# Twenty-four tiles a pass and five down products: an expert loop beside its scatter

## The chip, the cores and the metric

The kernel runs on one core of a Trainium2 chip. The metric is the device time of one execution in microseconds, lower is better. The core's engines run at the same time and wait for each other through semaphores: TensorE (PE; its weight loads are shown as PEld), VectorE (DVE), ScalarE (ACT), GpSimd (POOL) and SyncE (SP), which here only issues transfers. Transfers run on 16 DMA engines that all issuers share.

## The reference

Two layers over 16 sequences of 256 positions, 256 wide, each half of a layer followed by `layernorm(x + f(x))`: a time-mix recurrence, a mixture of experts, grouped attention with a distance bias, and a gated network with a Walsh-Hadamard transform. The change lies in the mixture of experts:

```python
probs = softmax(h @ router_w.T); top_vals, top_idx = top_k(probs, 4)   # 16 experts
comb = ...                                   # weight of each token for each expert
g = einsum('nh,ehi->eni', h, w_gate); u = einsum('nh,ehi->eni', h, w_up)
y = einsum('eni,eih->enh', silu(g) * u, w_down)          # i: 176 wide
routed = einsum('enh,ne->nh', y, comb)
```

Each of the 4096 tokens uses four experts. The hidden width of an expert is 176 = 128 + 48.

## The kernel before

The stages follow one another: time mix, router, shared expert, expert loop, attention, network. Products are made in 16-bit halves: a value is split into a high half and the rest, and `split_matmul` makes three products for each block of rows (hi by hi, lo by hi, hi by lo), the weights' halves being `moe_hi` and `moe_lo`.

The shared-expert stage scatters every token's row into slots in DRAM, sorted by expert, so that each tile of 128 slots belongs to one expert. The expert loop (`expert_stage`) goes through the 144 tiles, `BODY` = 12 of them a pass, in a loop of 12 passes on each engine (on VectorE and GpSimd the first pass stands alone ahead of it). What one tile needs, by engine:

- SP loads its 128 rows (L1230) into a ring of six, as soon as the tile six before is turned and weighed. At the head of each pass it also loads a twelfth of layer 1's weights (`prep.load`, L1442), after GpSimd has split the piece before.
- TensorE turns the rows (`turn_x`, L1257, four products), multiplies by the gate and up weights of the tile's expert (`gate_up`, six products, L113 to L115), turns the hidden values (`turn_hidden`, L1275, two transposes) and multiplies them by the down weights (`multiply_down`, six products of 256 columns: two blocks of 128 rows, the second with 48 of its rows in use). In one step it does `turn_x(n + 3)`, `gate_up(n + 2)`, `turn_hidden(n + 1)` and `multiply_down(n)`. The expert's number comes from `k.expert` through a register load, one per tile ahead of `turn_x` and two at each pass's start.
- ScalarE: `silu` (L1348), the copy of the turned rows (`ex_xt`, L1342), the high half of the hidden values (`ex_hhi`, L1353).
- VectorE: three small operations for the tile's weights and token numbers (L1378, L1381, L1383), the weighted product `hid` (L1390), the low half (`ex_hlo`, L1396), and the copy of the result into `y`, a ring of `YRING` = 4 tiles (`keep`, L1403).
- GpSimd adds `y` to the tokens' rows in DRAM with an indirect, accumulating DMA (L1323). Tiles alternate between two accumulators (`ACCS` = 2), and after the seventh tile of a pass GpSimd splits the loaded piece of layer 1's weights (L1448, L1450).

The waits that tie the scatters to the rest, from GpSimd and from VectorE (`hold` waits and then counts up):

```python
hold(pool, y_done.sem, y_done.after(n), add_waits)
hold(pool, added[s % ACCS], additions(i, s) - 16, add_waits)      # the addition two tiles before has landed
...
wait(dve, down_done, n)
dve.wait_ge(added[s % ACCS], additions(i, s) - 16 * (YRING // ACCS))   # the addition four tiles before
```

The attention stage begins by reading both accumulators from DRAM.

Of the kernel before, what the change touches and what calls it, by code (L numbers as in the profile page):

```python
# [13 lines left out]
ALU = mybir.AluOpType  # L14
# [38 lines left out]

META = 1 + 2 * E
ROW = H + META
BODY = 12
SLOT_TILES = -(-((TOK * TOPK + (P - 1) * E) // P) // BODY) * BODY
LOADS_AHEAD = 6
ACCS = 2
# [1115 lines left out]
def expert_stage(nc, k):  # L1175
# [8 lines left out]

    ITERS = SLOT_TILES // BODY
    RING, YRING = LOADS_AHEAD, 4
    assert BODY % RING == 0 and BODY % YRING == 0 and SLOT_TILES % BODY == 0

    with ExitStack() as ctx:
        def sb(name, shape, dt=F32):  # L1190
# [2 lines left out]
        def sem(name):  # L1193
# [7 lines left out]
        sil = sb("sil", [P, 2, I_MOE])  # L1201
        hid = sb("hid", [P, 2, EXPERT_BLOCKS * P])
        hhi = sb("hhi", [P, 2, EXPERT_BLOCKS * P], F16)
        hlo = sb("hlo", [P, 2, EXPERT_BLOCKS * P], F16)
        y = sb("y", [P, YRING, H])
        picked, weight = sb("picked", [P, 2, E]), sb("weight", [P, BODY])
        token = sb("token", [P, BODY], I32)
# [3 lines left out]
        x_turned, x_copied, up_done, sil_done, hid_done, turned, h_hi, h_lo, down_done, y_done, masked, weighed = (  # L1211
            Count(sem(n)) for n in ("x_turned", "x_copied", "up_done", "sil_done", "hid_done", "turned",
                                    "h_hi", "h_lo", "down_done", "y_done", "masked", "weighed"))
        prep = Layer1Split(nc, ctx, k, ITERS)
        block = ctx.enter_context(nc.Block())

        def wait(eng, count, n):
# [9 lines left out]
        @block.sync  # L1227
        def _(sp):
            def load(n, r):
                sp.dma_start(rows[:, r, :], k.d_slots[bass.ds(n * P, P)]).then_inc(loaded[r], 16)  # L1230

            for r in range(RING):
                load(r, r)
            with sp.Fori(0, ITERS) as i:
                for s in range(BODY):
                    n, r = i * BODY + s, s % RING
                    if s == 0:
                        prep.load(sp, i)
                    wait(sp, x_turned, n)
                    wait(sp, weighed, n)  # L1240
                    load(n + RING, r)
            for r in range(RING):
                sp.wait_ge(loaded[r], 16 * (SLOT_TILES // RING + 1))

        @block.tensor
        def _(pe):
# [32 lines left out]
            def multiply_down(n, par, expert):  # L1279
                wait(pe, h_lo, n)  # L1280
                wait(pe, y_done, n - 2)
                for b in range(EXPERT_BLOCKS):
                    cols = bass.ds(expert * (EXPERT_BLOCKS * H) + C_GU + b * H, H)
                    last = split_matmul(nc, ps[:, 6 + par, 0:H],
                                        [a[:, par, b * P:(b + 1) * P] for a in (hhi, hlo)],
                                        [w[:, cols] for w in (k.moe_hi, k.moe_lo)], b == 0,
                                        b == EXPERT_BLOCKS - 1)
                last.then_inc(down_done.sem, 1)

            for c in (x_turned, up_done, turned, down_done):  # L1290
# [9 lines left out]
            with pe.Fori(0, ITERS) as i:  # L1300
                experts = list(load_experts(i * BODY, 2))
                for s in range(BODY):
                    n = i * BODY + s
                    experts += load_experts(n + 2, 1)
                    turn_x(n + 3, (s + 3) % RING, arrival(i, s + 3), (s + 3) % 2)
                    gate_up(n + 2, s % 2, experts[s + 2])
                    turn_hidden(n + 1, (s + 1) % 2)
                    multiply_down(n, s % 2, experts[s])

        @block.gpsimd  # L1310
        def _(pool):
            nc.gpsimd.memset(hid[:, :, I_MOE:], 0.0)
            nc.gpsimd.tensor_copy(ident[:, :], k.ident[:, :]).then_inc(prepared, 1)
            prep.start(pool)

            def body(i, first=False):
                for s in range(BODY):
                    n = i * BODY + s
                    hold(pool, y_done.sem, y_done.after(n), add_waits)
                    if not (first and s < ACCS):  # L1320

                        hold(pool, added[s % ACCS], additions(i, s) - 16, add_waits)
                    nc.gpsimd.indirect_dma_start(k.d_acc[s % ACCS],  # L1323
                                                 bass.IndirectOffsetOnAxis(token[:, s:s + 1], 0),
                                                 y[:, s % YRING, :], None, compute_op=ALU.add)\
                        .then_inc(added[s % ACCS], 16)
                    if s == BODY // 2:
                        prep.split(pool, i)

            body(0, first=True)  # L1330
            with pool.Fori(1, ITERS) as i:
                body(i)
            for c in range(ACCS):
                pool.wait_ge(added[c], 16 * SLOT_TILES // ACCS)
                pool.sem_inc(add_waits, 1)
# [36 lines left out]
        def _(dve):  # L1372
# [13 lines left out]
            def hidden(n, par, s):  # L1386
# [2 lines left out]
                wait(dve, weighed, n)  # L1389
                nc.vector.scalar_tensor_tensor(out=hid[:, par, 0:I_MOE], in0=sil[:, par, :],  # L1390
                                               scalar=weight[:, s:s + 1], in1=ps[:, 2 + par, I_MOE:2 * I_MOE],
                                               op0=ALU.mult, op1=ALU.mult).then_inc(hid_done.sem, 1)

            def split_lo(n, par):
                wait(dve, h_hi, n)
                nc.vector.tensor_tensor(hlo[:, par, :], ps[:, 4 + par, 0:EXPERT_BLOCKS * P], hhi[:, par, :],  # L1396
                                        ALU.subtract).then_inc(h_lo.sem, 1)

            def keep(n, i, s, first):
                wait(dve, down_done, n)  # L1400
# [979 lines left out]
```

## Time and profile before

| | |
|---|---|
| median of three runs | 1783.16 us (1780.18 to 1783.25) |
| the profiled execution | 1785.59 us |
| its span in the trace | 1783.8 us |
| mean granted clock of TensorE | 0.912 |
| busy: PE, PEld, DVE, ACT, POOL | 1425.9, 927.5, 1112.1, 775.9, 847.5 us |
| expert loop: first to last scatter | 624.67 to 991.15 us |

Times within the trace count from the span's start. The span is what the instructions cover; the execution's own time is a little longer. Busy shares over the whole span mix stages with different limits, so the expert loop has to be read by itself. In the trace, `<-` after an idle time names what ended it; "issue" stands for idle time in which the engine waited for nothing that the profile shows. A granted clock of 1.00 is TensorE's 2.4 GHz; at the other level, 1.2 GHz, it is half.

### The profile page before, as it was taken

How to read it: one execution, taken by the hardware profiler on the slowest of the kernel's cores; microseconds unless marked ns; L12 is line 12 of the kernel's file. 1: busy time of each engine (PE TensorE's matmuls, PEld its weight loads, DVE VectorE, ACT ScalarE, POOL GpSimd, SP SyncE). 2: the span in 40 equal slices, each digit the busy share in tenths (PEclk: the TensorE clock that was granted, in tenths of full speed). 3: DMA queues.
4: the chain of work that ended last, by engine and by line, in shares of the span. 5: the costliest groups of instructions: out<-in, count | busy, mean ns of one | idle time of the engine just before them, and what ended most of it. 6: DMA issues, size and time to landing. Idle time of an engine off the chain costs nothing. (4 is left out here: it accounts for less than half of the span.)

```text
span 1783.8 us, 36815 instructions
## 1 busy us (share of the span) xinstructions
PE 1425.9 (80%) x10449; PEld 927.5 (52%) x10451; DVE 1112.1 (62%) x2613; ACT 775.9 (43%) x1562; POOL 847.5 (48%) x742
## 2 busy tenths in 40 slices
PE   3667572449999888998989168888899896999997
PEld 1333231427777666666666145555565563566564
DVE  3888985575565455565656367767666665454554
ACT  2656652324444344444444235454544442343443
POOL 2455462425556366666766327757567664000000
PEclk9878786569999999999999589989899997999999
DMA  6344543003223366666666510010000000000000
GB/s 209 125 134 143 166 127 126 1 17 111 104 104 110 114 115 122 115 122 117 119 113 119 150 55 1 2 48 1 2 1 2 1 1 1 1 24 12 12 24 24
DMA packets 94782, 129.19 MB, mean 72 GB/s; under 512 B 10480, under 2 KB 78320, under 8 KB 94320
## 3 DMA queue, kind: packets, MB, share of 16 engines
q1 hardware_dynamic: 67824, 90.29, 16.4%
q0 software_dynamic: 26880, 37.83, 12.0%
q8 instruction: 52, 0.85, 0.2%
q14 instruction: 26, 0.21, 0.0%
HBM read 55.23 MB, written 72.85 MB: 72 GB/s over the span
## 5 line engine op out<-in xcount | busy, mean ns | idle before, releaser
L1647 POOL TENSOR_TENSOR moe_lo<-moe_lo,moe_hi 128x512 f32<-128x512 f32 x192 | 249.2, 1314 | 170.8 <-ACT moe_lo L1842 169.2
L1323 POOL DMA_INDIRECT acc<-ex_y,ex_token x144 | 223.9, 1555 | 132.3 <-DVE ex_y L1403 72.3
L1842 ACT ACTIVATE moe_lo<-ps 128x512 f32<-128x512 f32 x192 | 114.5, 597 | 163.4 <-PE ps L1758 161.2
L1893 DVE TENSOR_REDUCE at_top<-ps 128x2 f32<-128x512 f32 (+1 forms) x204 | 130.5, 680 | 68.4 <-PE ps L1712 66.3
L1000 POOL DMA_INDIRECT slots<-sh_rows,sh_slot x128 | 124.3, 971 | 96.4 <-DVE sh_slot L1126 64.9
L1348 ACT ACTIVATE ex_sil<-ps 128x176 f32<-128x176 f32 x146 | 46.4, 318 | 211.1 <-PE ps L115 207.2
L1753 PE MATMUL ps<-at_q,moe_hi 128*128 128x512 f16 x384 | 117.7, 389 | 18.1 <-ACT moe_lo L1842 9.1
L113 PE MATMUL ps<-tm_xhi,l_hi 128*128 128x512 f16 x192 | 79.3, 413 | 65.9 <-POOL tm_xlo L299 65.9
L2084 POOL COPY ff_xc<-x 128x1024 f32 x9 | 10.3, 1140 | 219.1 <-PE ps L2097 209.9
L1390 DVE SCALAR_TENSOR_TENSOR ex_hid<-ex_sil,ex_weight,ps 128x176 f32<-128x176 f32 x146 | 58.0, 397 | 89.7 <-ACT ex_sil L1348 89.6
L113 PE MATMUL ps<-ff_xhi,l_hi 128*128 128x512 f16 x256 | 97.9, 382 | 2.4 <-DVE ff_xlo L2178 2.4
L114 PE MATMUL ps<-ff_xhi,l_lo 128*128 128x512 f16 x256 | 97.8, 382 | 0.0
L115 PE MATMUL ps<-ff_xlo,l_hi 128*128 128x512 f16 x256 | 97.8, 382 | 0.0
L113 PE MATMUL ps<-moe_hi,ex_xt 128*128 x292 | 93.9, 321 | 0.4 <-ACT ex_xt L1342 0.3
L1396 DVE TENSOR_TENSOR ex_hlo<-ps,ex_hhi 128x256 f16<-128x256 f32 x145 | 61.6, 425 | 52.0 <-ACT ex_hhi L1353 51.2
L2213 DVE TENSOR_TENSOR moe_lo<-moe_hi,ps 128x512 f32<-128x512 f32 x64 | 43.7, 683 | 79.9 <-ACT moe_hi L2157 79.9
L115 PE MATMUL ps<-moe_lo,ex_xt 128*128 x292 | 93.0, 318 | 0.0
L114 PE MATMUL ps<-moe_hi,ex_xt 128*128 x292 | 92.8, 318 | 0.0
L1143 DVE SCALAR_TENSOR_TENSOR sh_hid<-sh_sil,gate,ps 128x176 f32<-128x176 f32 x128 | 50.6, 395 | 63.8 <-ACT sh_sil L1092 61.4
L1342 ACT ACTIVATE ex_xt<-ps 128x512 f16<-128x512 f32 x147 | 86.9, 592 | 7.2 <-PE ps L1257 7.0
L1257 PE MATMUL ps<-ex_ident,ex_rows 128*128 128x128 f16 x588 | 57.8, 222 | 39.3 <-issue 21.7
L1758 PEld LDWEIGHTS ps<-at_shift,moe_hi 128*128 128x128 bf16 x768 | 60.5, 100 | 53.4 <-issue 9.7
(301 smaller groups left out, 4426.8 us busy)
## 6 DMA issues: line engine op xcount, KB each, us to landing
ex_rows<-slots SPq DMA_DIRECT2D x150, 144.5 KB
slots<-x SPq DMA_DIRECT2D x72, 289.0 KB, 4.2
tm_wraw<-in_moe SPq DMA_DIRECT2D x64, 186.0 KB, 2.4
moe_lo<-acc SPq DMA_DIRECT2D x8, 1024.0 KB, 6.8
acc<-x SPq DMA_DIRECT2D x34, 128.0 KB, 3.6
x<-in_x SPq DMA_DIRECT2D x4, 1024.0 KB, 11.1
acc<-x SPq DMA_DIRECT2D x8, 512.0 KB, 4.9
out<-x SPq DMA_DIRECT2D x8, 512.0 KB, 2.9
```

The costliest lines, as they stand in the source:

```text
L113: nc.tensor.matmul(out, stationary[0], moving[0], start=first, stop=False, skip_group_check=True)
L114: nc.tensor.matmul(out, stationary[1], moving[0], start=False, stop=False, skip_group_check=True)
L115: return nc.tensor.matmul(out, stationary[0], moving[1], start=False, stop=last, skip_group_check=True)
L1000: nc.gpsimd.indirect_dma_start(k.d_slots, bass.IndirectOffsetOnAxis(slot[:, u, j:j + 1], 0), rows[:, u, :], None).then_inc(scattered[q], 16)
L1323: nc.gpsimd.indirect_dma_start(k.d_acc[s % ACCS], bass.IndirectOffsetOnAxis(token[:, s:s + 1], 0), y[:, s % YRING, :], None, compute_op=AL ...
L1342: nc.scalar.activation(xt[:, par, :, :, :].rearrange("p a m t -> p (a m t)"), ps[:, par, :], ACT.Copy).then_inc(x_copied.sem, 1)
L1396: nc.vector.tensor_tensor(hlo[:, par, :], ps[:, 4 + par, 0:EXPERT_BLOCKS * P], hhi[:, par, :], ALU.subtract).then_inc(h_lo.sem, 1)
L1647: nc.gpsimd.tensor_tensor(pr[:, v % RING_P, :], ex[:, v % RING_E, :], bias[:, g, t - kt, :, :].rearrange("p r n -> p (r n)"), ALU.mult)\
L1753: nc.tensor.matmul(out.rearrange("p (r n) -> p r n", r=REP), keys[e][:, g, kt * P:(kt + 1) * P], q[:, :, t * P:(t + 1) * P], start=e == 0, ...
L1758: last = nc.tensor.matmul(out[:, r * P:(r + 1) * P], pick[:, g, r, :], shift_[:, par, t * P:(t + 1) * P], start=False, stop=r == REP - 1, ...
L1842: nc.scalar.activation(ex[:, v % RING_E, :], ps[:, 3 + v % 2, :], ACT.Exp, scale=SCALE)\
L1893: nc.vector.tensor_reduce(top[:, t, g, r0:r0 + heads], ps[:, 1 + u % 2, :].rearrange("p (r n) -> p r n", r=heads), AX_X, ALU.max).then_inc ...
```

## The change

Three things at once. The loop's passes become 24 tiles long, so there are six of them; layer 1's weights still come in twelve pieces, two a pass (`PREPS`). The experts' numbers are loaded four at a time (`AHEAD`). And the down product of a tile takes five products instead of six: the second block uses only 48 of its 128 rows, so the hidden values of those 48 are written a second time, to columns 192 to 239, and their transposes come out on rows 64 to 111. `hhi` holds the high halves on rows 0 to 47; on rows 64 to 127 VectorE overwrites the high halves with the low ones. The weights of the block stand twice as well, on rows 0 to 47 and 64 to 111. One product by `moe_hi` and one by `moe_lo` then take both halves at once.

```diff
-BODY = 12
+BODY = 24
+REST = I_MOE - P
...
+    PREPS, AHEAD = 2, 4
...
-        hlo = sb("hlo", [P, 2, EXPERT_BLOCKS * P], F16)
+        hlo = sb("hlo", [P, 2, P], F16)
...
-        prep = Layer1Split(nc, ctx, k, ITERS)
+        prep = Layer1Split(nc, ctx, k, PREPS * ITERS)
...
-                    if s == 0:
-                        prep.load(sp, i)
+                    if s % (BODY // PREPS) == 0:
+                        prep.load(sp, i * PREPS + s // (BODY // PREPS))
...
-                for b in range(EXPERT_BLOCKS):
-                    cols = bass.ds(expert * (EXPERT_BLOCKS * H) + C_GU + b * H, H)
-                    last = split_matmul(nc, ps[:, 6 + par, 0:H],
-                                        [a[:, par, b * P:(b + 1) * P] for a in (hhi, hlo)],
-                                        [w[:, cols] for w in (k.moe_hi, k.moe_lo)], b == 0,
-                                        b == EXPERT_BLOCKS - 1)
+                out = ps[:, 6 + par, 0:H]
+                cols, rest = (bass.ds(expert * (EXPERT_BLOCKS * H) + C_GU + b * H, H) for b in range(2))
+                split_matmul(nc, out, [a[:, par, 0:P] for a in (hhi, hlo)],
+                             [w[:, cols] for w in (k.moe_hi, k.moe_lo)], True, False)
+                for w in (k.moe_hi, k.moe_lo):
+                    last = nc.tensor.matmul(out, hhi[:, par, P:2 * P], w[:, rest], start=False, stop=w is k.moe_lo,
+                                            skip_group_check=True)
...
-                    experts += load_experts(n + 2, 1)
+                    if s % AHEAD == 0:
+                        experts += load_experts(n + 2, AHEAD)
...
-            nc.gpsimd.memset(hid[:, :, I_MOE:], 0.0)
+            nc.gpsimd.memset(hid[:, :, P + REST:P + P // 2], 0.0)
+            nc.gpsimd.memset(hid[:, :, P + P // 2 + REST:], 0.0)
...
-                    if s == BODY // 2:
-                        prep.split(pool, i)
+                    if s % (BODY // PREPS) == BODY // PREPS // 2:
+                        prep.split(pool, i * PREPS + s // (BODY // PREPS))
...
+                                               op0=ALU.mult, op1=ALU.mult)
+                again = P + P // 2
+                nc.vector.scalar_tensor_tensor(out=hid[:, par, again:again + REST], in0=sil[:, par, P:],
+                                               scalar=weight[:, s:s + 1], in1=ps[:, 2 + par, I_MOE + P:2 * I_MOE],
                                                op0=ALU.mult, op1=ALU.mult).then_inc(hid_done.sem, 1)
...
-                nc.vector.tensor_tensor(hlo[:, par, :], ps[:, 4 + par, 0:EXPERT_BLOCKS * P], hhi[:, par, :],
-                                        ALU.subtract).then_inc(h_lo.sem, 1)
+                nc.vector.tensor_tensor(hlo[:, par, :], ps[:, 4 + par, 0:P], hhi[:, par, 0:P], ALU.subtract)
+                low = hhi[P // 2:, par, P:2 * P]
+                nc.vector.tensor_tensor(low, ps[P // 2:, 4 + par, P:2 * P], low, ALU.subtract).then_inc(h_lo.sem, 1)
...
+    again = P + P // 2
+    down[:, again:again + REST] = a[F + "w_down"][:, P:]
```

## Rows read from the trace of the kernel before

**Rows 1.** Busy times, one pass: length, PE, PEld, DVE, ACT, POOL, clock, DMA share.

```profile
840.15:870.56 30.41, 27.61 (x213) 19.39 (x211) 17.42 (x68) 12.85 (x36) 20.54 (x14) 0.94 0.69 119
```

**Rows 2.** Timeline: copies of VectorE (the 37th, 61st, 144th) and their scatters.

```profile
718.13 0.41 DVE L1403 COPY ex_y<-ps 128x256 f32<-128x256 f32 x1
719.44 1.55 POOL L1323 DMA_INDIRECT acc<-ex_y,ex_token  x1 [0.60 <-issue]
...
777.27 0.41 DVE L1403 COPY ex_y<-ps 128x256 f32<-128x256 f32 x1
779.40 1.55 POOL L1323 DMA_INDIRECT acc<-ex_y,ex_token  x1 [1.94 <-issue]
...
985.91 0.42 DVE L1403 COPY ex_y<-ps 128x256 f32<-128x256 f32 x1 [0.93 <-DMA acc<-ex_y,ex_token]
...
991.15 1.55 POOL L1323 DMA_INDIRECT acc<-ex_y,ex_token  x1 [1.02 <-DMA acc<-ex_y,ex_token]
```

**Rows 3.** Timeline of GpSimd, later in the loop: the scatters.

```profile
838.29 1.56 POOL L1323 DMA_INDIRECT acc<-ex_y,ex_token  x1 [1.21 <-DMA acc<-ex_y,ex_token]
840.15 1.56 POOL L1323 DMA_INDIRECT acc<-ex_y,ex_token  x1 [0.30 <-issue]
842.85 1.56 POOL L1323 DMA_INDIRECT acc<-ex_y,ex_token  x1 [1.14 <-DMA acc<-ex_y,ex_token]
...
852.05 1.56 POOL L1323 DMA_INDIRECT acc<-ex_y,ex_token  x1 [1.15 <-DVE ex_y L1403]
...
857.67 1.57 POOL L1323 DMA_INDIRECT acc<-ex_y,ex_token  x1 [0.16 <-issue]
...
863.49 1.55 POOL L1323 DMA_INDIRECT acc<-ex_y,ex_token  x1 [2.39 <-DVE ex_y L1403]
```

**Rows 4.** The tile `ex_y`: who waited for its instructions, and the scatters' landing.

```profile
  DVE ex_y L1403: 4.5, 5
...
DMA to landing us min/median/max: 3.6/3.8/5.2
```

**Rows 5.** L1323 alone, twelve issues a stretch: length, busy (count), granted clock, DMA.

```profile
...
779.40:810.06 30.66, 18.67 (x13) 1.00 0.65 119
810.06:840.15 30.09, 18.68 (x13) 1.00 0.72 121
840.15:870.56 30.41, 18.67 (x12) 0.94 0.69 119
870.56:901.24 30.68, 18.63 (x12) 0.94 0.69 118
901.24:933.65 32.41, 18.68 (x12) 0.95 0.65 112
933.65:964.51 30.86, 18.70 (x12) 1.00 0.69 122
964.51:991.15 26.64, 17.12 (x12) 0.94 0.61 90
sum 366.48, POOL 222.35; mean POOL 18.53
```

**Rows 6.** Timeline of TensorE: a pass's first step, and two down products.

```profile
833.85 0.39 PE L1257 MATMUL ps<-ex_ident,ex_rows 128*128 128x128 f16 x4 [1.78 <-issue]
...
837.57 0.27 PE L113 MATMUL ps<-moe_hi,ex_hhi 128*128 x1
837.68 0.27 PE L114 MATMUL ps<-moe_hi,ex_hlo 128*128 x1
```

**Rows 7.** Groups of instructions, TensorE's first of each tile: busy, mean | idle before.

```profile
L1257 PE MATMUL ps<-ex_ident,ex_rows 128*128 128x128 f16 x588 | 57.8, 222 | 39.3 <-issue 21.7
```

**Rows 8.** Groups of instructions by shape, VectorE: busy, mean ns | idle before.

```profile
L1390 DVE SCALAR_TENSOR_TENSOR ex_hid<-ex_sil,ex_weight,ps 128x176 f32<-128x176 f32 x146 | 58.0, 397 | 89.7 <-ACT ex_sil L1348 89.6
L1396 DVE TENSOR_TENSOR ex_hlo<-ps,ex_hhi 128x256 f16<-128x256 f32 x145 | 61.6, 425 | 52.0 <-ACT ex_hhi L1353 51.2
L1378 DVE SCALAR_TENSOR_TENSOR ex_picked<-ex_rows,own 128x16 f32<-128x16 f32 x147 | 36.3, 247 | 6.8 <-DMA ex_rows<-slots 5.2 <-issue 1.4
```

More of the change, by code:

```diff
@@ L1186, in expert_stage @@
     RING, YRING = LOADS_AHEAD, 4
-    assert BODY % RING == 0 and BODY % YRING == 0 and SLOT_TILES % BODY == 0
+    PREPS, AHEAD = 2, 4
+    assert BODY % RING == 0 and BODY % YRING == 0 and SLOT_TILES % BODY == 0 and BODY % AHEAD == 0
     with ExitStack() as ctx:
```

## The prediction

> **What bounds the kernel now.** The change touches only the expert loop, 144 tiles, so I read that stretch. The chain that ended last doesn't help: it is followed back only to 1508 us, long after the loop. First view: the busy time of each engine in one pass of twelve tiles [rows 1]. TensorE is busy 27.61 of 30.41 us and GpSimd 20.54, so at first sight TensorE is the limit. The second view says otherwise. Each tile ends with a VectorE copy into `y` (L1403) and GpSimd's accumulating scatter of it (L1323), 144 of each, so the n-th copy and the n-th issue belong together. Early in the loop an issue follows its copy in about 1.3 us (718.13 to 719.44): GpSimd is waiting for tiles. From the 61st pair on it never does so again: all 84 pairs stand 1.8 to 7.4 us apart, the first of them 2.13 (777.27 to 779.40), the last 5.24 (985.91 to 991.15), and that last copy itself had to wait 0.93 us for an addition to free its slot of `y` [rows 2]. So for the last 84 tiles the scatters, not TensorE, set the pace, and TensorE is held back by them when the ring of four `y` tiles is full.
>
> Why the scatters are slow is in the third view [rows 3]. An issue occupies GpSimd 1.56 us and the next can follow 1.86 us after it began (838.29, 840.15). But two tiles share an accumulator, and an issue waits until the addition two before it has landed: 838.29 to 842.85 is 4.56 us a pair, 2.28 a tile. The landing itself takes 3.8 us from the issue in the middle case [rows 4]; the rest is the wait's end and the next start. Once in twelve tiles GpSimd also splits a piece of layer 1's weights: the pair around it takes 5.62 (852.05 to 857.67). SP, which had been waiting for the split, then loads the next piece, and the pair beside that transfer takes 5.82 (857.67 to 863.49). A pass at its best is thus 4 x 4.56 + 5.62 + 5.82 = 29.68 us. Passes with the backlog, from 779.40 to 964.51, took 30.66, 30.09, 30.41, 30.68, 32.41 and 30.86, mean 30.85; the last eleven tiles, with no piece left to load, 26.64 [rows 5]. From first to last issue it is 366.48 us.
>
> **TensorE's part of the change: real, and hidden.** Five down products replace six. Their starts are 0.11 us apart [rows 6], so 144 x 0.11 = 15.8 us of TensorE go. The loop's turn costs it 1.78 us (before 833.85) and in all 21.7 us of "issue" over twelve turns; with 24 tiles a pass half of them go, 10.9 us [rows 6, 7]. Loading four numbers at once leaves one load in four; what one costs no row shows alone. Its bounds are nothing, if TensorE's queue covers it, and the 39.3 - 21.7 = 17.6 us of other idle time before the same instruction [rows 7]. I take nothing, since it changes nothing: TensorE is relieved by 26.7 to 44.3 us, but 11 passes of the scatter chain can't be shorter than 29.68 us each. What hides the relief is that chain; were its cover gone, all of it would count.
>
> **VectorE's part: dearer, with room.** A second `scalar_tensor_tensor` of 128x48 lies between 0.247 us (16 columns) and 0.397 us (176); on the line through both, (397 - 247)/160 = 0.94 ns a column, it is 0.28 [rows 8]. `split_lo` of 128x256, 0.425 us, becomes a 128x128 and a 64x128. Each is at least half of it and at most all of it; by the same slope 0.305, so the two add 0.185, between 0 and 0.425. Together 0.46 us more a tile (0.25 to 0.82), 12 x 0.46 = 5.6 a pass, on 17.42 busy in 30.41 [rows 1]. Even at the upper end it is 27.3 us. The new product goes into the 0.36 us (52.0 us over 145) that VectorE waits for ScalarE's `hhi` anyway [rows 8]. Behind it on VectorE stand `split_lo`, the copy and the next tile's weights, and for those wait TensorE, GpSimd and, through the weights, SP's row loads. Later by under 0.5 us a tile, none falls behind a chain of 2.5 us a tile that has a backlog of up to four tiles. I cost this part at nothing; without the backlog it would be up to 0.46 us a tile, less what the `hhi` wait covers.
>
> **What is moved or split in form only.** The weight pieces keep their number (12 of 544 columns), their place (issue before every twelfth tile, split after its seventh) and their order on SP: the load still stands ahead of the row load of its tile, waits for GpSimd's previous split, and holds up the row loads behind it, for which TensorE waits once its six rows are used. Row loads, additions and their bytes are the same. The second clearing of `hid` precedes the first rows' arrival. These come to nothing.
>
> **The sum.** What remains to gain is GpSimd's time waiting for copies in the first sixty tiles. With a TensorE that needs 26.7 us less, the backlog should form in the first pass and stay. The loop is then 11 passes with backlog and the last eleven tiles. I take 30.41 for a pass: it is a measured pass with both parts of its extra cost, without the long 32.41, and half as many turns of TensorE's loop should disturb the landings a little less than the mean shows. 11 x 30.41 + 26.64 = 361.2 us, against 366.5: 5.3 us less. The bounds: the mean pass, 11 x 30.85 + 26.64 = 366.0, gain 0.5; the best pass seen, 30.09, gain 8.9; the ideal 29.68, gain 13.4. The rest of the program starts from the last landed addition and moves with it. The profiled execution took 1785.59 us, 1.8 of it outside its span of 1783.8, so 1780.3 after. The three runs have their median at 1783.16, 2.4 lower, so the forecast for runs is 1777.9 us.
>
> **Rivals.** *A: TensorE still sets the pace*, and the relief counts in full: 1783.2 - 26.7 = 1756.5, or less if the loads count. For it speaks the busy share of 0.91 [rows 1]; against it that a pair would have to beat 4.56 us, which additions 3.8 us from landing don't allow [rows 3, 4]. *B: the backlog is no faster than what it replaces.* The six passes average 30.85, all eleven full ones (366.48 - 26.64)/11 = 30.89; then the gain is 0.5 us, 1782.7. For it speaks that the slowest pass, 32.41, is one with backlog; against it that the best, 30.09, is too [rows 5]. A pass over 30.57 us gains less than 0.2%. *C, the other sign: fuller rings make SP's bursts worse.* The later GpSimd splits, the longer SP stands before its weight load, and the more row loads follow it at once, into the next additions. If one more pair in each pass took 5.82 instead of 4.56, a pass would be 30.41 + 1.26 = 31.67 and the loop 375.0, 8.5 us more: 1791.7. It decides from 31.2 us a pass. One backlog pass of six was that long [rows 5]. *D, also slower: TensorE's clock.* Waiting more, TensorE may be granted less. Passes from 840.15 to 933.65 already show a granted clock of 0.94 and 0.95, that is, an eighth to a tenth of the time at 1.2 instead of 2.4 GHz [rows 5]. Of 27.61 us busy in a pass, about 1.8 is that; less 12 x 0.11, some 24.5 us remain at full clock, with 0.9 us of loop turn. With a share f of the time at the lower level a pass needs 24.5/(1 - f/2) + 0.9, which passes 30.41 from f = 0.34; at f = 0.4 it is 31.5, and the loop 373.1, 6.6 us more, 1789.8. The Trainium skill (TensorE: Matmul & The Clock Gate, "Part 1: The HAM clock gate") has the lower clock as the default and the higher one granted only while TensorE is kept busy; by that rule the waits on a full ring would be what brings D about. The trace agrees as far as 0.94 in three such passes, and 1.00 in others, goes.
>
> **How the numbers follow.** About 0.2%, 3.6 us, is what runs of this kernel can tell from no change; the three runs spread 3.1. Forecast (29.7 to 30.57 us a pass) 0.50, A 0.04, B (30.57 to 31.2) 0.37, C 0.06, D 0.03. So faster 0.54, same 0.37, slower 0.09. The range runs from the ideal pass, 1783.2 - 13.4 = 1769.8, to B's end, 1783.2 - 0.5 plus about 2 for the runs' own spread, 1785. Below 1769.8 lies A, above 1785 C and D, and some of B: under 0.2 together. The forecast's own range is 1769.8 to 1779.6.
>
> **What would show it.** Right: GpSimd's issues stand over 1.8 us behind their copies from the first or second pass on; passes measure 30.1 to 30.6 us; copies wait for additions many times instead of five [rows 4]; TensorE shows about 27 us less busy and turn time but more idle time; the loop's end is 3 to 9 us earlier, the stages behind it unchanged. Wrong: issues that again follow copies in 1.3 us (TensorE or VectorE sets the pace), pairs longer than 4.6 us away from the weight pieces (C), or a granted clock well under 0.9 in the loop (D).

## The result and the profile after

The changed kernel takes 1811.24 us (1810.65 to 1812.12, four runs), the kernel before on the same chip 1782.52 (1780.18 to 1783.25, four runs): a ratio of 1.0164, 95% interval 1.0146 to 1.0181. It is slower by 1.6%, beyond the upper end of the range. The profiled execution took 1810.65 us, its span is 1808.7, 24.9 more than before; TensorE's mean granted clock is 0.910 (0.912).

First view: the same windows of twelve scatters as in [rows 5] (length, GpSimd's busy time and count, granted clock, DMA share, GB/s).

```profile
657.28:691.10 33.82, 18.62 (x13) 0.95 0.66 112
691.10:722.53 31.43, 18.65 (x12) 1.00 0.65 113
722.53:757.20 34.67, 18.63 (x12) 0.90 0.63 108
...
985.21:1014.10 28.89, 17.12 (x11) 0.94 0.57 91
sum 389.39, POOL 222.33; mean POOL 18.53
```

From first to last scatter it is 389.39 us instead of 366.48, so 22.9 of the 24.9 us are lost inside the loop. The eleven full passes average (389.39 - 28.89)/11 = 32.77 us, against 30.89. Of the three shown in a row, the middle one holds no turn of the 24-tile loop (31.43), the other two do (33.82, 34.67); even without a turn it is longer than most passes before.

Second view: TensorE's timeline, the first product of each tile (L1259) and the last of the tile before (L1289); then one turn of the loop.

```profile
701.29 0.39 PE L1259 MATMUL ps<-ex_ident,ex_rows 128*128 128x128 f16 x4
703.34 0.39 PE L1259 MATMUL ps<-ex_ident,ex_rows 128*128 128x128 f16 x4
...
705.29 0.27 PE L1289 MATMUL ps<-moe_lo,ex_hhi 128*128 x1
707.73 0.38 PE L1259 MATMUL ps<-ex_ident,ex_rows 128*128 128x128 f16 x4 [2.17 <-issue]
...
717.98 0.38 PE L1259 MATMUL ps<-ex_ident,ex_rows 128*128 128x128 f16 x4 [1.92 <-issue]
...
752.43 0.39 PE L1259 MATMUL ps<-ex_ident,ex_rows 128*128 128x128 f16 x4 [3.67 <-issue]
...
755.09 0.63 PE L1259 MATMUL ps<-ex_ident,ex_rows 128*128 128x128 f16 x4
...
757.96 0.39 PE L1259 MATMUL ps<-ex_ident,ex_rows 128*128 128x128 f16 x4
```

Tiles stand 2.05 us apart, faster than any tile before (its starts are 2.34 apart in the middle case). But ahead of every fourth tile TensorE stands still for about 2.1 us, and its own rows name nothing that it waits for: that is where the four expert numbers are read. Four tiles take 10.25 us (707.73 to 717.98), twelve 30.8; the scatters' best was 4 x 4.56 + 5.62 + 5.82 = 29.68. At the loop's turn, where two more numbers are read, the stop is 3.67 us, and the next two tiles take 2.66 and 2.87, part of it at the lower clock.

The group of instructions shows the same as a sum, to set beside [rows 7]:

```profile
L1259 PE MATMUL ps<-ex_ident,ex_rows 128*128 128x128 f16 x588 | 59.2, 225 | 88.1 <-issue 83.1
```

The list of TensorE's waits within the loop (in total, times, longest) counts 35 such stops, where before had 12 (21.0 us).

```profile
PE ps L1259 <- issue: 80.7, 35, 3.9
```

The trace does hold the cause, though not among the busy rows. Asked for the tile `expert`, it gives the register loads of TensorE's sequencer, which works through the engine's instruction stream (PEldq; count, then ns min/median/max, first and last start). Within the loop, before and then after:

```profile
L1249 PEldq TENSOR_LOAD <-expert x153: 297/307/702, 624.4 to 981.3; - x153
...
L1251 PEldq TENSOR_LOAD <-expert x40: 546/1138/1318, 629.1 to 998.9; - x40
```

One number took 0.31 us to load in the middle case, four take 1.14. All that the sequencer does on the line of the load at the stop ahead of 707.73:

```profile
L1251 PEldq FUSED_REGOPS  x5: 42/146/151, 705.0 to 707.3; - x5
L1251 PEldq SEQ_ASSERT  x4: 18/18/18, 706.7 to 707.5; - x4
L1251 PEldq TENSOR_LOAD <-expert x1: 1295/1295/1295, 705.1 to 705.1; - x1
```

The load runs from 705.1 to 706.4. Then each of the four values is tested, a register operation and an assertion, one about every 0.27 us until 707.5. The last product ahead of the stop begins at 705.29, only 0.2 us after the load, so little of this is covered.

Third view: the timeline of a copy and its scatter just after a stop, to compare with [rows 2].

```profile
700.43 0.42 DVE L1413 COPY ex_y<-ps 128x256 f32<-128x256 f32 x1
701.81 1.55 POOL L1328 DMA_INDIRECT acc<-ex_y,ex_token  x1 [2.38 <-DVE ex_y L1413]
```

Who waited for instructions on the tile `ex_y`, as in [rows 4] (us, times); VectorE's own line is gone:

```profile
  POOL acc L1328: 124.9, 72
```

The scatter follows its copy in 1.38 us: GpSimd waits for tiles again, all through the loop (62 of 144 lags from a copy to its issue are under 1.5 us, before 34). No copy waits for an addition any more, where five did. Issues still do, 39 of them for 45.0 us in all, since three tiles of four come 2.05 us apart, faster than the scatters' 2.28; but over four tiles TensorE is the slower one. So the limit has moved from the scatters to TensorE (e7 tests this), although TensorE has less to do: it is busy 1407.3 us instead of 1425.9.

VectorE's new operations cost what was forecast (groups by shape, as in [rows 8]):

```profile
L1399 DVE SCALAR_TENSOR_TENSOR ex_hid<-ex_sil,ex_weight,ps 128x48 f32<-128x48 f32 x146 | 37.6, 258 | 0.0
L1405 DVE TENSOR_TENSOR ex_hlo<-ps,ex_hhi 128x128 f16<-128x128 f32 x145 | 42.3, 292 | 9.6 <-ACT ex_hhi L1358 8.5 <-issue 0.2
L1407 DVE TENSOR_TENSOR ex_hhi<-ps,ex_hhi 64x128 f16<-64x128 f32 x145 | 42.7, 294 | 1.9
```

258 + 292 + 294 - 425 = 419 ns a tile, against an estimate of 460.

### The profile page after: what moved, and what is told of

Read it like the earlier page. It is cut to its first block and busy times, and to the rows that moved or that the text cites. A ratio compares the mean times of both kernels' runs of the same rounds, so it can differ in the third digit from the quotient of the medians.

```text
span 1808.7 us, 36418 instructions
## 1 busy us (share of the span) xinstructions
PE 1407.3 (78%) x10305; PEld 925.8 (51%) x10307; DVE 1178.6 (65%) x2904; ACT 775.4 (43%) x1562; POOL 845.4 (47%) x743
## 5 line engine op out<-in xcount | busy, mean ns | idle before, releaser
L1259 PE MATMUL ps<-ex_ident,ex_rows 128*128 128x128 f16 x588 | 59.2, 225 | 88.1 <-issue 83.1
L114 PE MATMUL ps<-moe_hi,ex_xt 128*128 x292 | 96.0, 329 | 0.5 <-ACT ex_xt L1347 0.5
L1259 PEld LDWEIGHTS ps<-ex_ident,ex_rows 128*128 128x128 f16 x588 | 44.3, 101 | 101.1 <-issue 92.3
L115 PE MATMUL ps<-moe_hi,ex_xt 128*128 x292 | 95.0, 325 | 0.0
## 6 DMA issues: line engine op xcount, KB each, us to landing
x<-in_x SPq DMA_DIRECT2D x4, 1024.0 KB, 10.9
```

Of the source, the lines that this page charges most:

```text
L114: nc.tensor.matmul(out, stationary[0], moving[0], start=first, stop=False, skip_group_check=True)
L115: nc.tensor.matmul(out, stationary[1], moving[0], start=False, stop=False, skip_group_check=True)
L1259: last = nc.tensor.matmul(ps[:, par, (h * KT + m) * P:(h * KT + m + 1) * P], xs[:, r, h * H + m * P:h * H + (m + 1) * P], ident[:, :], sta ...
```

## The experiments

Ratios are to the kernel before on the same chip, with 95% intervals. Where a kernel has four accumulators (`sums` in the label), attention still adds only the first two.

| run | median us | ratio |
|---|---|---|
| e1_long_one | 1787.68 | 1.0013 [1.0003, 1.0023] |
| e2_short_four | 1825.88 | 1.0225 [1.0205, 1.0245] |
| e3_five_only | 1786.93 | 0.9999 [0.9988, 1.0010] |
| e4_long_only | 1786.61 | 1.0004 [0.9993, 1.0015] |
| e5_sums_before | 1782.91 | 0.9985 [0.9971, 1.0000] |
| e6_sums_one | 1771.50 | 0.9922 [0.9898, 0.9946] |
| e7_sums_four | 1814.04 | 1.0157 [1.0114, 1.0199] |
| e8_sums_none | 1726.20 | 0.9663 [0.9632, 0.9695] |
| e9_sums_moved | 1766.89 | 0.9892 [0.9874, 0.9911] |
| e10_three_sums_moved | 1792.16 | 1.0034 [1.0022, 1.0046] |
| e11_three_sums_short | 1802.99 | 1.0081 [1.0059, 1.0103] |
| e12_sums_twice | 1859.76 | 1.0413 [1.0390, 1.0436] |
| e13_four_unchecked | 1788.77 | 1.0026 [1.0012, 1.0041] |
| e14_sums_unchecked | 1740.62 | 0.9761 [0.9740, 0.9782] |
| e15_three_unchecked | 1773.59 | 0.9930 [0.9907, 0.9954] |
| e16_sums_six | 1773.23 | 0.9930 [0.9912, 0.9948] |
| e17_sums_four_unchecked | 1761.42 | 0.9868 [0.9852, 0.9885] |
| e18_three_short_six | 1754.41 | 0.9831 [0.9814, 0.9847] |

### Which of the three parts loses the time

**e1_long_one**: the kernel after with single numbers.

```diff
-    PREPS, AHEAD = 2, 4
+    PREPS, AHEAD = 2, 1
```

> The changed kernel, with the expert numbers loaded one at a time again (24 tiles a pass and five products stay). Loads theory: four loads in a row stop TensorE's instruction stream for 2.1 us, one alone for some 0.2 us; a tile is then 2.05 + 0.2 = 2.25 us for TensorE, the scatters set the pace again at 30.1 to 30.9 us per twelve tiles, and the kernel takes 1774 to 1783 us, the time forecast first. Length theory (the rival): the stops are the price of the long pass, whose instructions have to be fetched; they stay every fourth tile or so, and the time stays at 1800 to 1811 us.

The whole loss is gone, 1.0164 to 1.0013. TensorE's group in this run, and then its tile `ex_y` (who waited, and the landing):

```profile
L1259 PE MATMUL ps<-ex_ident,ex_rows 128*128 128x128 f16 x588 | 58.1, 222 | 48.0 <-ACT ex_xt L1347 23.8 <-issue 14.5 <-DMA ex_rows<-slots 5.0
```

```profile
  DVE ex_y L1413: 18.3, 18
...
DMA to landing us min/median/max: 3.6/3.9/6.3
```

The backlog is now there from the first pass on (6 lags under 1.5 us, 18 copies that wait for additions), as forecast. Yet the 1774 to 1783 us of the theory did not come: passes take 29.5 to 32.6 us, 31.1 in the mean. That is rival B. Longer landings (3.9 us in the middle, up to 6.3) would fit; what lengthens them was not tested.

**e2_short_four**: the kernel before with that part alone.

```diff
-                    experts += load_experts(n + 2, 1)
+                    if s % 4 == 0:
+                        experts += load_experts(n + 2, 4)
```

> The kernel before, with nothing changed but that the expert numbers are loaded four at a time. Loads theory: three tiles of four run at 2.16 us, the fourth with a stop of 2.1 us, and the turn of the pass, with six loads, takes 3.7 us instead of 1.8: 12 x 2.16 + 2 x 2.1 + 3.7 = 33.8 us a pass, the loop about 400 us instead of 366, the kernel 1812 to 1824 us. Length theory: no stops in a pass of 12 tiles, 1780 to 1785 us.

1825.88 us, 2.2% slower and a little over what was expected; passes of 33 to 35.3 us. The four numbers lose the time alone, and more of it with twice as many turns.

**e3_five_only** is the kernel before with the five products, **e4_long_only** that with 24-tile passes.

```diff
 # e3, against after
-BODY = 24
+BODY = 12
-    PREPS, AHEAD = 2, 4
+    PREPS, AHEAD = 1, 1
 # e4, against before
-BODY = 12
+BODY = 24
...
```

The rest of e4's edit keeps layer 1's weights in twelve pieces.

> The kernel before, with the five down products and the copy of the 48 rows alone (12 tiles a pass, one number at a time). Loads theory with the scatters as the next limit: TensorE 12 x 2.25 + 1.8 = 28.8 us a pass, under the scatters' 30.4, so the kernel takes 1775 to 1782 us. If VectorE's two more operations set the pace (rival), a tile takes over 2.55 us and the kernel is no faster than before, 1783 us or more.

> The kernel before, with 24 tiles a pass alone (six products, one number at a time). Loads theory with the scatters as the next limit: six turns of 1.8 us less for TensorE, 29 to 30 us per twelve tiles against the scatters' 30.4, so 1776 to 1783 us. Length theory: the long pass alone brings stops, 1795 us or more. Between them: VectorE's turn, which took 2.3 to 3.3 us in the changed kernel, costs five times some 2 us, 1785 to 1793 us.

Neither moves the time. In e4, 46 copies wait for additions, 56.9 us in all: what the fewer turns save is paid back at the ring. VectorE's turn is 0.29 to 0.32 us there, so the theory that prices it has the right time for the wrong reason. In e3 something else shows:

```profile
L1259 PE MATMUL ps<-ex_ident,ex_rows 128*128 128x128 f16 x588 | 58.2, 222 | 56.0 <-ACT ex_xt L1347 24.2 <-issue 22.6 <-DMA ex_rows<-slots 5.2
```

Idle time other than "issue" is 33.4 us, before 17.6 [rows 7]: 15.8 us more, as much as the saved products were to give, and tiles start 2.34 us apart in the middle case, as before. The saved products only lengthen the stop at the next number. The copy named there, `ex_xt`, isn't what the product waits for: `turn_x(n + 3)` needs the copy of tile n + 1, and the one that has just ended is that of n + 2. Nor is it VectorE, the rival: TensorE's products that need its results show no idle time before them.

### What the relief is worth with looser scatters

**e5_sums_before** (before), **e6_sums_one** (e1) and **e7_sums_four** (after) with four accumulators, so that an issue waits for the addition four before it; **e8_sums_none** is e6 with numbers read at a pass's head only, every tile using the first.

```diff
-ACCS = 2
+ACCS = 4
 # e8 too, against after
-                    if s % AHEAD == 0:
-                        experts += load_experts(n + 2, AHEAD)
+                    experts += experts[0:1]
```

> The kernel before with four accumulators in place of two, so that a scatter waits for the addition four tiles back; the result leaves out what goes into the third and fourth. Landing theory: the wait for the landing was one of two limits, the other being TensorE, whose early passes, without a backlog, took 30.5 to 31.2 us; both stand at about 30.9 us a pass, so little changes: no copy waits for an addition, issues follow copies in 1.3 us throughout, 1780 to 1787 us. Traffic theory (the rival: the transfers as a whole, not the wait, set the pace): the same time, but a backlog of scatters in the later passes as before.

> 24 tiles a pass, five products, one number at a time, as the first experiment, but with four accumulators; the result leaves out what goes into the third and fourth. Landing theory: with that wait gone TensorE's relief counts: 12 x (2.05 + 0.27) us and half a turn of 1.8 are 28.7 us per twelve tiles, up to 0.6 more if VectorE's turn is longer; the loop takes some 340 us instead of 367, the kernel 1758 to 1768 us. Traffic theory: no faster than with two accumulators, 1783 us or more.

> The changed kernel (numbers loaded four at a time) with four accumulators; the result leaves out what goes into the third and fourth. Loads theory: TensorE with its stops is already the limit at 10.3 us per four tiles, so nothing is gained but the few tiles around the split of layer 1's weights: 1804 to 1812 us. If the scatters had a part in the loss: under 1800 us.

> As the kernel with four accumulators and one number at a time, but the numbers are loaded only at the head of each pass of 24 tiles, two of them, and all the tiles of the pass use the first one; the result leaves out the other experts and what goes into two accumulators. Loads theory: TensorE runs its 2.05 us a tile, 24.6 us per twelve and half a turn, 25.5 to 27 us, so the kernel takes 1725 to 1745 us; against the kernel with one number at a time this gives the price of a single load, some 0.2 to 0.3 us a tile. If single loads cost nothing, it takes the same as that one.

e5 gains next to nothing: with 114 lags under 1.5 us TensorE sets a pass of some 30.7 us by itself. In the kernel before two limits lay within 1% of each other, and loosening one alone (e4, e5) showed the other. e6 loosens both and gains 0.8%, a little less than expected. e7 keeps after's loss: the stops set the pace without any help from the scatters. e8 shows the price of even single numbers: (1771.50 - 1726.20)/144 = 0.31 us a tile, or more, since VectorE is busy 38.46 of 40 us there (780 to 820) and may itself hold e8 back.

### What a number costs

**e9_sums_moved** (e6, the number read behind the gate and up products) asked whether more queued work would cover it; **e12_sums_twice** reads each number twice.

```diff
 # e9, against e6
...
                     gate_up(n + 2, s % 2, experts[s + 2])
+                    if s < BODY - 1:
+                        experts += load_experts(n + 3, 1)
                     turn_hidden(n + 1, (s + 1) % 2)
 # e12, against e6
                         experts += load_experts(n + 2, AHEAD)
+                        load_experts(n + 2, AHEAD)
```

> Four accumulators, five products, 24 tiles a pass, one number at a time as before, but the load stands behind the six gate-and-up products of a tile (for the tile after) instead of ahead of the turn of the rows; the result leaves out what goes into the third and fourth accumulator. Cover theory: a load stops the issue of TensorE's instructions for about 0.6 us, and what TensorE still has in its queue covers it; behind six products of 0.15 us the cover is whole, a tile takes 2.05 us, and the kernel comes near the one without loads, 1726 to 1742 us. Stop theory: a load costs TensorE its 0.3 us wherever it stands, 1763 to 1773 us as with the load ahead of the turn.

> Four accumulators, five products, 24 tiles a pass, each tile's number loaded twice in a row, ahead of the turn of the rows; the result leaves out what goes into the third and fourth accumulator. Cover theory: loads in a row cost 0.63 us each and the queue covers some 0.4 us once, so the second load counts in full: 144 x 0.63 = 91 us over the single load, 1845 to 1870 us. If each load cost the same 0.3 us: 1810 to 1822 us.

Cover falls in e9: the stop moved along, to `turn_hidden`, and the tiles stay 2.33 us apart. The sequencer is no further ahead at either place: the load begins at 800.8 in e6 and the last product ahead of it at 801.10, in e9 at 701.5 and 701.75. e12 came out as the cover theory had it: tiles 2.98 us apart, 88 us over e6, 0.61 a tile, so the second number counts in full, where the first costs 0.31. TensorE's row there, with the ScalarE copy that the trace names as releaser in a second fence:

```profile
703.52 0.38 PE L1259 MATMUL ps<-ex_ident,ex_rows 128*128 128x128 f16 x4 [0.88 <-ACT ex_xt L1348]
```

```profile
702.13 0.59 ACT L1348 ACTIVATE ex_xt<-ps 128x512 f16<-128x512 f32 x1
```

The copy ended at 702.72, 0.8 us before the product began. A releaser that has long been done is not the cause.

Reading a number is two things, as the sequencer's records above show: a register load (four values come in one load) and a bounds test of each value. **e13_four_unchecked** (after), **e14_sums_unchecked** (e6) and **e17_sums_four_unchecked** (e7) leave out the tests (the reason given in the code is shortened here).

```diff
-                                                                min_val=0, max_val=E - 1)[1]
+                                                                min_val=0, max_val=E - 1,
+                                                                skip_runtime_bounds_check_because="...")[1]
```

> The kernel after, with one thing taken away: the bounds test that the program makes on each expert number it has read into a register (two compares and a trap if it is not 0 to 15; the computed result is the same). Four numbers still come in one register load. Theory 'loads': fetching the four values is what stops TensorE, so the stop of 2.1 us ahead of every fourth tile stays and the time stays near after's, 1805 to 1815 us, ratio about 1.014. Theory 'tests': the four tests behind the load are what it costs, so the stop shrinks to under 0.5 us, TensorE's tiles stand 2.05 us apart throughout, the scatters set the pace again, and the time is that of the single numbers, 1780 to 1790 us, ratio 0.997 to 1.002.

> Four accumulators, single numbers, 24 tiles, five products (as e6_sums_one, 1771.5 us), without the bounds test on the numbers. As there, the additions of the third and fourth accumulator are left out of the result. Theory 'loads': a tile stays at 2.33 us on TensorE and the time near 1770. Theory 'tests': a tile falls to about 2.0 us, as without any number (e8_sums_none, 1.97), and the time to 1725 to 1740, ratio 0.966 to 0.975. In between, by the share that each part has of the 0.31 us a tile.

> As e14_sums_unchecked (four accumulators, no bounds tests, 24 tiles, five products; ratio 0.9761) but with four numbers a load, as in the change; the additions of the third and fourth accumulator are left out of the result. It asks whether fetching four at once saves or costs once the tests are gone. Theory 'one stop is worse than four short ones': in e13_four_unchecked a group takes 3 x 2.05 + 3.1 = 9.25 us of TensorE, singles 4 x 2.17 = 8.7, so 36 x 0.57 = 20 us more than e14, ratio 0.984 to 0.990. Theory 'one load is cheaper than four': ratio below 0.976.

e13's timeline has shorter stops, not none (last product of a tile, first of the next):

```profile
703.68 0.27 PE L1290 MATMUL ps<-moe_lo,ex_hhi 128*128 x1
704.90 0.38 PE L1260 MATMUL ps<-ex_ident,ex_rows 128*128 128x128 f16 x4 [0.94 <-ACT ex_xt L1348]
```

Half of the 2.1 us are the four tests, half the load of four values (1.01 us in the sequencer's record of this stop, where the assertions are gone); the "tests" theory had the time right and the stop (under 0.5) wrong. With groups of about 9.2 us TensorE is level with the scatters, so no gain follows. In e14 the test of a single number proves worth (0.9922 - 0.9761) x 1785 / 144 = 0.20 us a tile, which leaves (0.9761 - 0.9663) x 1785 / 144 = 0.12 for its load. These are what sticks out beyond the running products; the load itself lasts 0.30 us in e14's trace. The Trainium skill (Runtime: NRT & Kernel Launch, "Instruction fetch mechanics") puts the register loads from HBM that the runtime adds at about 200 ns a register, even in bulk. From the row on the chip that this kernel reads, a value took 0.31 us alone and 1.14/4 = 0.28 in a load of four: more than that figure, and as there four at once save little. e17 against e14 is the grouping itself, without tests: 1.1% slower. One stop for four numbers is worse than four short ones.

**e16_sums_six**, e6 with the six products (four accumulators put into e4):

```diff
-ACCS = 2
+ACCS = 4
```

> As e6_sums_one (four accumulators, single numbers, 24 tiles, 1771.5 us) but with the six down products and the VectorE work of before; the additions of the third and fourth accumulator are left out of the result. It asks what five products are worth where the scatters don't cover it. Theory 'products count': 144 x 0.11 = 15.8 us more, 1787, tiles 2.44 us apart. Theory 'hidden under the number': a tile of TensorE is as long as its stream of instructions with the number's share in it, 2.33 us either way, the saved product only lengthens the stop ahead of the next tile; then 1768 to 1775.

1773.23 against e6's 1771.50: the product is worth next to nothing there either. With a tested number TensorE's tile is 2.33 us with five products and 2.40 with six, and e6's loop is 6.0 us shorter (349.3 against 355.3), not 15.8. Part of that may be lost to VectorE, whose turns take 11.3 us in e6's loop and don't stand out in e16's.

### Whole kernels

**e10_three_sums_moved**: e9 with three accumulators, a ring of six `y` tiles, and the third sum added at attention's head (the edit is shown against after, without e9's lines). **e11_three_sums_short** is that with 12-tile passes.

```diff
-ACCS = 2
+ACCS = 3
-    RING, YRING = LOADS_AHEAD, 4
+    RING, YRING = LOADS_AHEAD, 6
...
+        third = there(0, F32, AU, H)
...
+                nc.vector.tensor_tensor(settled[:, mine, :], settled[:, mine, :], third[:, :, :], ALU.add)\
+                    .then_inc(pre_vec.sem, 1)
```

> A whole kernel: the changed one with the load moved behind the gate-and-up products, one number at a time, and three accumulators, all three summed at the head of attention (one more clearing in the time mix, four more loads of 512 KB a group and one more sum in attention). Cover and landing theories together: the loop some 26.5 us per twelve tiles, 50 us less than before, of which attention's further sum takes back 5 to 15: 1737 to 1755 us. If the cover fails: 1768 to 1783 us.

> The same whole kernel with 12 tiles a pass. Six more turns of TensorE's loop at 1.8 us are 11 us; VectorE's turn, 2.3 to 3.7 us in the long pass and 0.3 in the short, is mostly hidden behind TensorE's. So 3 to 12 us slower than with 24 tiles; if VectorE's turn is what a turn really costs, no slower.

e10's loop is 344.4 us, 22 shorter than before's, but from last scatter to end it takes 818.2 us instead of 792.65: the third sum's loads and additions give back 25.5, so the time misses both of e10's theories. e11 is 10.8 us slower still, six turns of 1.8.

**e15_three_unchecked** is e10 with the numbers ahead of the turned rows and no tests; **e18_three_short_six** is the kernel before with three accumulators and no tests, nothing else.

> A whole kernel: three accumulators, all summed at the attention stage's head as in e10_three_sums_moved (1792.2 us), single numbers ahead of the turned rows, 24 tiles, five products, no bounds test. Theory 'loads': 1790 to 1798, like e10, and no gain over before. Theory 'tests': the loop falls from 344 to 310 to 320 us and the time to 1758 to 1770, ratio 0.985 to 0.991, faster than before and after.

> As the whole kernel e15_three_unchecked (three accumulators, no bounds tests, single numbers; ratio 0.993), but with the twelve-tile passes and six down products of before. It asks what the other two parts of the change bring once the numbers are cheap and the scatters loosened. Theory 'long passes alone': six turns of 1.8 us, 11 us more than e15, ratio 0.998 to 1.001. Theory 'long passes and the product': 11 + 15.8 = 27 us more, ratio 1.006 to 1.010. Theory 'nothing more to gain': ratio 0.991 to 0.995.

Both beat before and after, e15 by a little less than its theory of the tests had it (1758 to 1770 us). e18 contradicts all three of its theories: without the long passes and the five products it is 1% faster than with them. The edits, e15's against e10 and e18's against before (with e10's other lines for the third sum):

```diff
 # e15
-    PREPS, AHEAD = 2, 4
+    PREPS, AHEAD = 2, 1
...
+                    if s % AHEAD == 0:
+                        experts += load_experts(n + 2, AHEAD)
...
-                    if s < BODY - 1:
-                        experts += load_experts(n + 3, 1)
 # e18
-ACCS = 2
+ACCS = 3
-    RING, YRING = LOADS_AHEAD, 4
+    RING, YRING = LOADS_AHEAD, 6
...
 # both
+                                                                skip_runtime_bounds_check_because="...")[1]
```

One pass and the whole loop of e15, with each engine's busy time (length, PE, PEld, DVE, ACT, POOL, clock), then what its VectorE waited for in the loop:

```profile
870.10:899.54 29.44, 25.75 (x204) 17.41 (x202) 24.03 (x96) 13.09 (x36) 20.54 (x14) 1.00 0.78 130
sum 326.45, PE 304.25 PEld 210.44 DVE 281.72 ACT 154.57 POOL 244.69; mean PE 25.35 PEld 17.54 DVE 23.48 ACT 12.88 POOL 20.39
```

```profile
DVE ex_picked L1385 <- issue: 16.7, 8, 4.1
DVE ex_hlo L1407 <- ACT ex_hhi L1360: 7.8, 43, 0.2
```

The same two views of e18:

```profile
833.35:859.38 26.03, 24.99 (x220) 19.57 (x218) 18.70 (x72) 12.98 (x38) 20.49 (x14) 1.00 0.80 140
sum 311.92, PE 296.94 PEld 230.92 DVE 221.45 ACT 154.18 POOL 244.86; mean PE 24.74 PEld 19.24 DVE 18.45 ACT 12.85 POOL 20.41
```

```profile
DVE ex_hlo L1398 <- ACT ex_hhi L1355: 50.6, 143, 0.6
DVE ex_hid L1392 <- ACT ex_sil L1350: 35.8, 117, 1.6
```

In e15 VectorE is busy 281.7 of 326.5 us and stands 16.7 at the turns of its long pass, more than the 14.5 us by which this loop is longer than e18's. That VectorE is the bound there, by the work that the five products put on it, fits but is not shown: TensorE is busy 304.3 us. In e18 VectorE waits for ScalarE before each tile's work, so it has room; TensorE is busy 296.9 of 311.9. That loop is 54.6 us shorter than before's; attention gives back 24.9 (1752.9 - 935.4 = 817.5 from the last scatter to the end). In e15 it is 822.7, so 5 of the 19 us between the two lie behind the loop, unexplained.

## Why the prediction was wrong, step by step

**What bounds the kernel: right, but one of two.** The scatter chain and its prices hold. TensorE lay closer behind than the sum took it: e5 shows it at about 30.7 us a pass by itself.

**TensorE's part: the step that failed.** "Loading four numbers at once leaves one load in four ... Its bounds are nothing ... and the 39.3 - 21.7 = 17.6 us" was bounded as a gain only. Four numbers still mean four values and four tests, and in one place they stop TensorE for 2.1 us that its queued work doesn't cover. With everything else the change brings, the loop lost 22.9 us; against e1, which reads the numbers singly, the term is a loss of (1.0164 - 1.0013) x 1785 = 27 us. That "what one costs no row shows alone" was wrong too: the records of the tile `expert` in the trace of before have 0.31 us for each load, and with them four at once could have been priced. The 17.6 us were no bound on the price either: numbers one by one cost at least 0.31 us a tile (e6, e8), 45 us in all; that this equals the length of a load is chance, as the test has its part in it (e14). An idle row shows only the part of a number that sticks out beyond the running products. That is also why the 15.8 us of the saved product, correctly counted, were worth nothing in e3 and little in e16, where no scatter covers them. The 10.9 us of the turns fit: e6 gains 11.4 us over e5 (with the product), and with six products (e16) it is (0.9985 - 0.9930) x 1785 = 9.8.

**VectorE's part: right under its condition.** 0.42 us a tile where 0.46 was estimated, hidden while TensorE or the scatters are slower. Its clause "without the backlog it would be up to 0.46 us a tile" fits e15 against e18, 19.2/144 = 0.13 us a tile, but that holds the longer pass too. For VectorE's own turn the prediction had no term; it grew from 0.28 us to 2.3 and more.

**Moved pieces.** Nothing in after or e1 points to them as a cost of their own.

**The sum, had the numbers stayed single.** 30.41 us a pass was too low by about 0.7: e1 brings the backlog of the forecast and the time of rival B. That half as many turns would disturb the landings less, the reason for going below the mean pass, no run shows: e4 has half the turns and passes of 31.1. Of the rivals none named the mechanism. A saw the limit on TensorE, with the wrong sign of its time; C's and D's places are not where it went: stretches of after without a turn keep a granted clock of 1.00 and are slow all the same (31.43), and from 640 to 1000 us the clock is 0.97 both before and after. The sign listed for "wrong", issues that follow copies in 1.3 us, is the one that came.

**Left open**: how attention could add a third sum for less than 25 us, and why the sequencer is no more than some 0.3 us ahead of the products when it comes to a number, wherever that stands (e6, e9); neither was tried further.

## What to carry to other kernels

An engine's own instruction stream is a resource. In the engine's rows, register loads, bounds tests and branches showed here only as "issue" or under a releaser that was long done; the price of a load stands in the sequencer's records, found by asking for the tile that is loaded. An edit that touches them needs a price on the loss side as well. Bundling small hidden costs into one place can turn them into a stop that nothing covers. When relief on one engine brings nothing, look for the second limit just behind the first, and loosen both: here tests off and a third accumulator together gave 1.7%, and the change's own two reliefs were then in the way.

## What was unexpected in the hardware

A bounds test on a register value costs TensorE 0.2 us alone and (2.17 - 0.94)/4 = 0.3 in a group of four, about as much as the load of a value (0.28 to 0.31 us). And VectorE's turn of the 24-tile pass is not free:

```profile
752.90 0.23 DVE L1383 SCALAR_TENSOR_TENSOR ex_picked<-ex_rows,own 128x16 f32<-128x16 f32 x1 [2.70 <-issue]
```

2.3 to 3.3 us in after, hidden behind TensorE's stop, up to 4.1 in e15; with 12 tiles it was 0.28. The length in tiles alone doesn't do it: e4 lengthens the pass and nothing else, and shows 0.29 to 0.32, e16 no turn that stands out. Nor do the five products' further operations alone: 0.27 in e3. Only kernels with both have it, those with the most VectorE instructions in a pass. They also move more on queue q14, of the kind "instruction" (packets, MB, share of the 16 DMA engines' span; before, e4, after):

```profile
q14 instruction: 26, 0.21, 0.0%
...
q14 instruction: 30, 0.25, 0.0%
...
q14 instruction: 50, 0.41, 0.1%
```

By the Trainium skill (Runtime: NRT & Kernel Launch, "Instruction fetch mechanics") a branch back to instructions outside the window that the sequencer holds has to fetch them first. The packets agree with that; that the turn waits for them is not shown.
